# First sigmoid batch prepared between the softmax layer's experts, and an early choice of the two best experts for 24 of 32 token tiles

### What is the reference?

```
x = x + softmax_attention(layernorm(x), ctx, ctx)     # 16 heads of 16
x = x + ffn(layernorm(x))                             # per batch: one of 8 experts, 256 -> 512 -> 256, then Wo
# layer 1, attention: q from layernorm(x), k and v from ctx
qh = layernorm_per_head(q @ Wq.T, gq, bq) * D ** -0.5
kh = layernorm_per_head(k @ Wk.T, gk, bk)
x = x + (sigmoid(qh @ kh.T) @ vh) @ Wp.T + bp
# layer 1, mixture: routing of all 4096 tokens
logits = layernorm(x) @ Wr + br
top_vals, top_idx = top_k(logits, 2)
w = softmax(top_vals)
key_mat = where(flat_idx == arange(8)[:, None], w_flat, -1e30)
kv, ki = top_k(key_mat, cap)                          # each expert keeps its cap best tokens
... gather, two matmuls with gelu, gate, scatter-add, residual, layernorm
```

### What does the change do?

The preparation of batch 0 leaves the sigmoid block. A class `FirstSigmoidBatch` does it between the experts of batches 3 to 7, in buffers and PSUM banks of the softmax attention; the stacks are allocated outside both blocks so that they outlive the first. Weights and constants of the sigmoid layer are fetched and set at experts 1 and 2 instead of at the end. The choice of the two best experts becomes a class `TwoBest`, used twice: for tiles 0 to 23 on VectorE in the last sigmoid batch, for tiles 24 to 31 at the start of the mixture; two sigmoids replace the exponential and the division. The diff, cut:

```diff
--- before.py
+++ after.py
+        attention = FirstSigmoidBatch(
+            nc, x, ident, minus_half, later, stacks=(q_stack[1], k_stack[1]), proj=values, square=v_ones[1], deviations=sums,
+            rest=oT, parts=(ctxT, xT), xn=xn, xT=(wq, wk), small=(stats, moments, var_eps, rstd), banks=(ps_a, ps_max[0]))
...
             for b in range(1, B - 1):
                 ffn.fetch_weights(sp, b + 1)
-            sp.wait_ge(pv_ready, A_WEIGHTED)
-            later.fetch(sp, io)
+                if b + 1 == 2:
+                    sp.wait_ge(pv_ready, A_WEIGHTED)
+                    later.fetch(sp, io)
+            for k in range(4):
+                attention.stack(sp, k)
+            for landed in later.stacked:
+                sp.wait_ge(landed, 192)
...
+            def prepared(b):
+                if b == 3:
+                    attention.evacuate(act, later.KEYS0)
+                    attention.evacuate(act, later.KEYS1)
+                elif b == 4:
+                    attention.evacuate(act, later.XT0)
+                    attention.evacuate(act, later.XT1)
+                elif b == 5:
+                    attention.evacuate(act, later.QUERIES0)
+                    attention.evacuate(act, later.QUERIES1)
+                    attention.evacuate(act, later.VARIANCES)
+                elif b == 7:
+                    attention.v_tiles(act, 0)
+                    attention.v_tiles(act, 1)
+
             for b in range(B):
-                ffn.activations(act, b)
+                ffn.activations(act, b, prepared)
...
-                if b == B - 2:
+                if b == 1:
                     pool.wait_ge(pv_ready, A_WEIGHTED)
                     later.set_constants(nc)
+                if b == 3:
+                    attention.invert_deviation(pool)
+                if b == 6:
+                    for k in range(4):
+                        attention.remainder(pool, k)
+                        attention.third(pool, k)
...
+                if b == 6:
+                    attention.scale(dve, 0)
+                    attention.scale(dve, 1)
                 ffn.output(dve, b - 1)
                 if b in (1, 3):
                     ffn.policy_step(dve, 1, {1: 0, 3: 4}[b])
-            dve.wait_ge(pv_ready, A_WEIGHTED)
-            later.centre_weights(nc, dve)
+                if b == 2:
+                    dve.wait_ge(pv_ready, A_WEIGHTED)
+                    later.centre_weights(nc, dve)
+                if b == 3:
+                    dve.wait_ge(ffn.x_done, 2)
+                    attention.statistics(dve)
+                    attention.centre(dve)
+                if b == 5:
+                    attention.invert_std(dve)
+                if b == 6:
+                    attention.second(dve, 0)
+                    attention.scale(dve, 2)
+                    attention.second(dve, 1)
+                    attention.scale(dve, 3)
+                    attention.second(dve, 2)
+                    attention.second(dve, 3)
...
+                if b == 3:
+                    attention.prepare(pe, later.KEYS0)
+                elif b == 4:
+                    attention.prepare(pe, later.XT0)
+                elif b == 5:
+                    attention.prepare(pe, later.QUERIES0)
+                    attention.prepare(pe, later.QUERIES1)
+                elif b == 6:
+                    attention.spread(pe, 0)
+                    attention.spread(pe, 1)
+                elif b == 7:
+                    attention.prepare(pe, later.V0)
+                    attention.prepare(pe, later.V1)
                 ffn.outputs(pe, b - 1)
                 if b == 2:
                     ffn.policy_matmul(pe, 1, 1)
+                elif b == 3:
+                    attention.prepare(pe, later.KEYS1)
+                elif b == 4:
+                    attention.prepare(pe, later.XT1)
+                elif b == 5:
+                    attention.prepare(pe, later.VARIANCES)
+                elif b == 6:
+                    attention.spread(pe, 2)
+                    attention.spread(pe, 3)
                 ffn.down(pe, b)
                 if b + 1 < B:
+                    if b in (3, 4, 5):
+                        pe.wait_ge(later.a_empty, {3: later.KEYS1, 4: later.XT1, 5: later.VARIANCES}[b] + 1)
+                    elif b == 6:
+                        pe.wait_ge(later.d_empty, 4)
                     ffn.transpose_x(pe, b + 1)
...
+        between(b)
...
+class FirstSigmoidBatch:
...
+    def stack(self, sp, k):
+        of = self.of
+        _, is_q, c = of.PROJ[k]
+        dst = self.q_stack if is_q else self.k_stack
+        for part, ready in enumerate((of.part0, of.part1, of.part2)):
+            sp.wait_ge(ready, k + 1)
+            for j in range(PAIRS):
+                if (Q_PARTS if is_q else K_PARTS)[j] == part:
+                    sp.dma_start(dst[HD * j:HD * (j + 1), HC * c:HC * (c + 1), :], self.parts[k % 2][:, part, :]
+                                 ).then_inc(of.stacked[k % 2], 16)
...
+    def evacuate(self, act, item):
+        of = self.of
+        act.wait_ge(of.a_ready, item + 1)
+        if item in (of.XT0, of.XT1):
+            self.nc.scalar.copy(self.xT[item - of.XT0], self.bank(item)[:]).then_inc(of.a_empty, 1)
+        elif item == of.VARIANCES:
+            self.nc.scalar.activation(self.head_std, self.bank(item)[:], ACT.Sqrt, bias=of.eps[:, 0:1]).then_inc(of.a_empty, 1)
+        else:
+            k = [i[0] for i in of.PROJ].index(item)
+            self.nc.scalar.copy(self.proj[:, k, :], self.bank(item)[:]).then_inc(of.squared, 1)
+            self.nc.scalar.activation(self.square[:, k, :], self.bank(item)[:], ACT.Square).then_inc(of.a_empty, 1)
+    def v_tiles(self, act, t):
+        of = self.of
+        act.wait_ge(of.a_ready, of.V0 + t + 1)
+        if t == 0:
+            act.wait_ge(of.v_consts, 4)
+        for odd in range(2):
+            ins = self.nc.scalar.copy(
+                of.v_pad[0][:, 2 * t:2 * t + 2, :, odd, HD * odd:HD * (odd + 1)],
+                self.bank(of.V0 + t)[:].rearrange("p (t h o d) -> p t h o d", t=2, h=HC, o=2)[:, :, :, odd, :])
+            ins.then_inc(of.squared if odd == 0 else of.a_empty, 1)
+    def invert_deviation(self, pool):
+        pool.wait_ge(self.of.var_ready, 1)
+        self.nc.gpsimd.tensor_tensor(self.rstd[:], self.var_eps[:], self.minus_half[:], ALU.pow).then_inc(self.of.rstd_ready, 1)
+    def remainder(self, pool, k):
+        pool.wait_ge(self.of.part0, k + 1)
+        if k >= 2:
+            pool.wait_ge(self.of.part2, k - 1)
+        self.nc.gpsimd.tensor_tensor(self.rest[:, k % 2, :], self.proj[:, k, :], self.parts[k % 2][:, 0, :], ALU.subtract
+                                     ).then_inc(self.of.rest_ready, 1)
+    def third(self, pool, k):
+        pool.wait_ge(self.of.part1, k + 1)
+        self.nc.gpsimd.tensor_tensor(self.parts[k % 2][:, 2, :], self.rest[:, k % 2, :], self.parts[k % 2][:, 1, :], ALU.subtract
+                                     ).then_inc(self.of.part2, 1)
+    def statistics(self, dve):
+        V, of = self.nc.vector, self.of
+        for t in range(NT):
+            V.bn_stats(self.stats[:, t, :], self.x[:, t, :]).then_inc(of.stats_ready, 1)
+        dve.wait_ge(of.stats_ready, NT)
+        V.memset(self.var_eps[:], EPS).then_inc(of.moments_ready, 1)
+        for t in range(NT):
+            V.bn_aggr(self.moments[:, t, :], self.stats[:, t, :]).then_inc(of.moments_ready, 1)
+        dve.wait_ge(of.moments_ready, NT + 1)
+        V.tensor_tensor(self.var_eps[:], self.moments[:, :, 1], self.var_eps[:], ALU.add).then_inc(of.var_ready, 1)
+    def centre(self, dve):
+        dve.wait_ge(self.of.rstd_ready, 1)
+        for t in range(NT):
+            self.nc.vector.tensor_scalar(self.xn[:, t, :], self.x[:, t, :], self.moments[:, t, 0:1], self.rstd[:, t:t + 1],
+                                         ALU.subtract, ALU.mult).then_inc(self.of.xn_ready, 1)
+    def invert_std(self, dve):
+        V, of = self.nc.vector, self.of
+        dve.wait_ge(of.a_empty, of.VARIANCES + 1)
+        V.reciprocal(self.head_rstd, self.head_std).then_inc(of.inverted, 1)
+        dve.wait_ge(of.inverted, 1)
+        V.tensor_copy(self.rstd_high, self.head_rstd).then_inc(of.inverted, 1)
+        dve.wait_ge(of.inverted, 2)
+        V.scalar_tensor_tensor(self.head_std, self.rstd_high, of.not_first, self.head_rstd, ALU.mult, ALU.add
+                               ).then_inc(of.inverted, 1)
+        dve.wait_ge(of.inverted, 3)
+        V.tensor_copy(self.rstd_next, self.head_std).then_inc(of.inverted, 1)
+        dve.wait_ge(of.inverted, 4)
+        V.scalar_tensor_tensor(self.rstd_parts, self.rstd_next, of.is_third, self.head_std, ALU.mult, ALU.add
+                               ).then_inc(of.head_rstd_ready, 1)
+    def scale(self, dve, k):
+        V, of = self.nc.vector, self.of
+        is_q = of.PROJ[k][1]
+        dve.wait_ge(of.d_ready, k + 1)
```

(201 more changed lines are left out.)

58 lines of the change are left out of this document (20 added, 38 removed).

### What does the profiler show before the change?

One profiled execution on the slowest core, in us unless ns is written; L12 is line 12 of the kernel. 1 busy time (PEld: TensorE's weight loads), 2 busy tenths in 40 slices (PEclk: granted clock), 3 DMA queues, 4 the chain that ended last, 5 costly groups with the idle time before them and its releaser, 6 DMA issues. The chain is left out here.

```text
span 1694.5 us, 23171 instructions
## 1 busy us (share of the span) xinstructions
PE 1448.3 (85%) x6906; PEld 687.2 (41%) x6906; DVE 906.6 (54%) x2098; ACT 801.0 (47%) x1455; POOL 484.3 (29%) x463
## 2 busy tenths in 40 slices
PE   3999998999899989998599989989992069999994
PEld 1232433323233325554223333333331048877773
DVE  2878777686777754432444335434426822233194
ACT  1365555464555662322487767767770021112260
POOL 3213122120303013240321122122211035556565
PEclk8799999898999999999799999999995579999997
DMA  8636163452617021120664575467435014445552
GB/s 140 137 57 84 39 71 58 53 75 42 78 28 84 23 61 52 52 91 13 87 66 76 83 87 77 75 81 90 72 53 178 6 32 112 112 115 148 137 185 86
DMA packets 130830, 135.52 MB, mean 80 GB/s; under 512 B 20574, under 2 KB 118246, under 8 KB 130726
## 3 DMA queue, kind: packets, MB, share of 16 engines
q1 hardware_dynamic: 121798, 120.33, 39.4%
q0 software_dynamic: 7920, 13.12, 3.7%
q10 hardware_dynamic: 1008, 0.92, 0.2%
HBM read 54.61 MB, written 24.64 MB: 47 GB/s over the span
## 5 line engine op out<-in xcount | busy, mean ns | idle before, releaser
L513 DVE TENSOR_REDUCE a_neg_max<-a_max 128x1 f32<-128x512 f32 x512 | 325.1, 681 | 99.2 <-PE a_max L696 93.1
L347 ACT ACTIVATE arena<-a_score 128x512 f32<-128x512 f32 x512 | 280.6, 598 | 201.2 <-PE a_score L717 195.3
L1453 ACT ACTIVATE c_probs<-c_score 128x512 f32<-128x512 f32 x512 | 268.3, 621 | 79.0 <-PE c_score L1744 63.0
L696 PE MATMUL a_max<-a_k_stack,a_q_stack 97*128 97x512 bf16 x512 | 207.3, 407 | 32.7 <-DVE a_neg_max L513 17.4
L717 PE MATMUL a_score<-a_q_stack,a_k_stack 100*128 100x512 bf16 x512 | 201.5, 397 | 20.2 <-DMA a_q_stack<-a_neg_rows 12.7
L1744 PE MATMUL c_score<-c_q_stack,c_k_stack 96*128 96x512 bf16 x512 | 156.0, 388 | 34.2 <-DMA c_q_stack<-c_parts 22.1
L2591 PE MATMUL e_ps_y<-d_w,e_hT 128*128 128x256 f32 x640 | 141.5, 383 | 3.8 <-DVE e_y L2482 3.0
L731 PE MATMUL a_pv<-arena,a_v_ones 128*32 128x512 f32 x1024 | 143.2, 633 | 0.2 <-ACT a_sums L328 0.2
L2576 PE MATMUL e_ps_h<-e_xT,d_w 128*128 128x320 f32 x512 | 142.1, 439 | 0.5 <-ACT e_xT L2362 0.5
L2369 ACT ACTIVATE e_hT<-e_ps_h,d_b 128x640 f32<-128x640 f32 x64 | 50.7, 793 | 191.4 <-PE e_ps_h L2576 191.4
L1758 PE MATMUL c_pv<-c_probs,arena 128*32 128x512 f32 x1024 | 139.1, 615 | 0.0
(11 more groups left out here) (357 smaller groups left out, 1971.5 us busy)
## 6 DMA issues: line engine op xcount, KB each, us to landing
d_w<-mw SPq DMA_DIRECT2D x16, 1024.0 KB, 7.5
a_k_stack<-a_parts SPq DMA_DIRECT2D x96, 128.0 KB, 4.3
a_q_stack<-a_parts SPq DMA_DIRECT2D x96, 128.0 KB, 6.2
c_k_stack<-c_parts SPq DMA_DIRECT2D x96, 128.0 KB, 5.5
c_q_stack<-c_parts SPq DMA_DIRECT2D x96, 128.0 KB, 7.5
a_q_stack<-fw SPq DMA_DIRECT2D x16, 512.0 KB, 4.1
a_ctxT<-ctxT SPq DMA_DIRECT2D x8, 512.0 KB, 3.8
a_values<-a_sums SPq DMA_DIRECT2D x128, 32.0 KB, 2.0
```

The source lines that it names most:

```text
L347: nc.scalar.activation(probs[:, kc, hh, :], ps_score[hh % 2][:], ACT.Exp, scale=SCALE).then_inc(probs_ready, 1)
L513: nc.vector.tensor_reduce(neg_max[:, (v // HG) % 2, s, v % HG:v % HG + 1], ps_max[(4 * v + s) % MX_RING][:], AX.X, ALU.max, negate=True).t ...
L696: nc.tensor.matmul(ps_max[(4 * v + s) % MX_RING][:], q_stack[par][0:K_MAX, v, s * P:(s + 1) * P], k_stack[par][0:K_MAX, v, :], start=True, ...
L1453: nc.scalar.activation(probs[:, kc, hh, :], ps_score[hh][:], ACT.Sigmoid, scale=SCALE).then_inc(probs_ready, 1)
```

### What were the times without the change?

| what | value |
|---|---|
| time, median of 3 (lowest to highest) | 1695.38 us (1687.7 to 1697.1) |
| the profiled execution, time / span | 1696.28 us / 1694.5 us |
| granted TensorE clock, mean | 0.93 |
| busy, share of the span: TensorE | 1448.3 us, 85% |
| VectorE | 906.6 us, 54% |
| ScalarE | 801.0 us, 47% |
| GpSimd | 484.3 us, 29% |

### Did it help?

Run time went down by 1.3%.

The changed kernel takes 1679.06 us (median of 7, 1664.44 to 1681.85) against 1697.1 us for the kernel before, run again beside it (median of 7, 1687.7 to 1707.44). The ratio is 0.9867 with a 95% interval of 0.9838 to 0.9895: 1.3% faster. Single runs of one kernel differ by up to 1.2%, so single stages are compared in the traces, between marks that both kernels have. The profiled execution after has a span of 1680.1 us; with 1681.85 us it is the slowest of its seven.

A forecast was written before the change was run, and what follows sets the result against it. TensorE was taken to bound the expert stage, and nothing the hole behind it by throughput. The hole gives 38.1 - 14.4 - 4 = about 20 us, the choice 4.5: 1695.4 - 20 - 4.5 = about 1671 us, range 1661 to 1681.

The forecast's parts named there:

- the hole before the sigmoid layer: Between last expert and first sigmoid score: a serial chain of 38.1 us is emptied, giving about 20 us net.
- That TensorE pays its work in full among the experts: Between the experts, where TensorE has no room: the chain's moved matmuls cost about 14.4 us.
- 2 us of waits: Batch 6 of the experts: TensorE waits for VectorE's second pair of splits, which need a stacking transfer first; 2 us allowed.
- That the rest of the chain hides: Between the experts: VectorE and ScalarE are half idle, each step gets about 19 us, so most of their work hides.
- The feared outcome: Among the experts: in-order queues return 38.1 us as stalls, plus 14.4 of matmuls, about 1705 us; chance of slower 0.03.
- The 2 us for entering the new block: At the start of the sigmoid block: 2 us allowed for entering it and a function table.
- That the early choice is free in the last batch because VectorE prepares nothing more there: Last sigmoid batch: 24 early tiles fall where VectorE prepares nothing more; no cost was set against the 4.5 us saved.
- The 4.5 us forecast for the mixture: Start of the mixture: choosing for 8 of 32 tiles takes about 5.5 us instead of 10.1, saving 4.5 us.

### Why the prediction held in its total and missed in one step

The forecast was 1671 us, within 1661 to 1681; measured were 1679.06 us, near the upper end. The total fell inside the range because its largest term was right; one term that was counted as a gain gave nothing, and the width of the range took that up. About 24.5 us were forecast to go; against the kernel before in the same series (1697.1 us) 18.0 went.

**The main cause of the gain is the hole before the sigmoid layer.** From the end of the last expert to the first score, 37.4 us passed before the change (38.1 in the forecast, which counted in the last addition of 0.69 us), in which a serial chain ran with TensorE busy for 14.4 us. After it 0.5 us pass. The experts, where TensorE was busy 95% of the time, became 14.8 us longer. With only this part of the change, and the whole choice of experts left in the mixture, the kernel took 1676.79 us, ratio 0.9863 (0.9822 to 0.9905): no different from the full change, whose ratio is 0.9867 (0.9838 to 0.9895). That kernel still has the new form of the choice, worth 1.1 us in its trace.

**That TensorE pays its work in full among the experts: right.** Forecast were 14.4 us and 2 us of waits. TensorE's busy time there rose by 13.4 us, and one new wait of 1.5 us appeared in batch 6, where it was expected, behind VectorE's own wait of 4.4 us for a stacking transfer. With the matmuls of keys, queries and values done twice, 10.3 us of work, the experts took 177.5 us instead of 167.2, both at a granted clock of 1.00.

**That the rest of the chain hides: right.** VectorE got 17.5 us more work in that stage and ScalarE 10.1 (after it they were busy for 45% and 31% of it), and the stretch grew only by TensorE's part and that wait. The feared outcome, in which the in-order queues give the 38 us back as stalls (1705 us), did not come: of TensorE's waits among the experts only that one was new.

**The 2 us for entering the new block: right in size, wrong in kind.** The entry took half a microsecond. But the context of the second batch was still fetched at the block's start, and TensorE waited 2.45 us for it, and ran at a granted clock of 0.50 for 5 us behind; the hole had hidden that transfer. With this context fetched during the experts the wait was gone and the first batch took 85.3 us instead of 89.9; that the whole kernel gains by it is not shown (1678.5 us).

**That the early choice is free in the last batch because VectorE prepares nothing more there: wrong.** This is the step that failed. The 4.5 us forecast for the mixture came (5.0 measured, 10.13 to 5.14), but the stretch between the last two logits inside the sigmoid stage grew from 43.89 to 49.79 us. VectorE had spare time in the batch, but not at that place: fourteen operations were put at the batch's start, ahead of a copy that TensorE needs. The copy came 6.1 us later, and TensorE waited 2.46 us for it and 1.16 us for rows that came late behind it; most of the rest is TensorE's work at a lower clock. In the kernel with those matmuls done twice, with the same wait of 2.46 us and the clock at 1.00, the stretch took 47.96 us, so the place alone cost 4.1 us and the lower clock of the other execution some 1.8. With the same operations put behind the copy and the rest of the batch's critical VectorE work, the stretch took 44.25 us, as the forecast had assumed. That kernel took 1670.8 us; that this is the forecast's total is in part chance, as its ratio to the kernel before, 0.9831 (0.979 to 0.9871), overlaps the changed kernel's.

### What carries over to other kernels?

Work that fills an idle stretch is not free when the engine that gets it bounds the place it moves to; count that engine's busy time there and take it off; here, apart from one wait of 1.5 us, it was all that was charged in the traces. For an engine with slack, ask not how much it has in the stage but what stands behind the new work in its queue, and who waits for that. Look also at what the idle stretch used to hide, such as a transfer that was issued at its start.

### What did the runs show of the hardware that was not expected?

The early choice ran slower beside GpSimd's additions. Two VectorE operations with two inputs, on 128x192 numbers, took 1.02 and 0.68 us while GpSimd worked (1212.97 to 1216.87 us in the changed kernel) and 0.36 us each where the choice stood later in the batch and GpSimd was idle. An operation with one input and a constant took 0.58 us there and 0.26 here, a reduction, also with one input, 0.62 and 0.61. From the first operation of the choice to the seventh 4.21 us passed instead of 2.65. GpSimd's four additions took 2.77 us beside the choice, 2.42 where the choice stood later. The Trainium skill, on the page "SBUF — State Buffer" in the section "SBUF: two separate sides", says that VectorE and GpSimd take a shared pair of ports in turns, each holding it for a whole instruction, when VectorE reads two SBUF inputs and GpSimd's instruction reads SBUF. The trace agrees in kind: the operations with two inputs stretched, from 0.36 to 1.02 and 0.68 us, and the reduction did not.

TensorE's clock fell after a short wait in one execution and not in another. The windows of the changed kernel around its wait of 2.46 us for the copy that stands behind the early choice (us, then the busy us and instructions of TensorE, its weight loads, VectorE, ScalarE and GpSimd, then the granted clock, the DMA share and GB/s):

```profile
1218.20:1221.00 2.80, 0.59 (x6) 0.10 (x2) 2.59 (x7) 1.93 (x6) 0.00 (x0) 1.00 1.14 126
1221.00:1226.00 5.00, 4.75 (x18) 2.32 (x18) 0.89 (x2) 1.44 (x3) 0.00 (x0) 0.66 0.22 23
```

After 2.8 us in which TensorE worked for 0.59, the mean granted clock was 0.66, so part of the stretch ran at the lower of the two levels, 1.2 GHz. Eight matmuls that take 1.89 us at the full clock took 2.81. In the kernel that does the matmuls of the preparation twice, TensorE waited 2.46 us for the same copy, and the clock stayed:

```profile
1221.90:1224.70 2.80, 0.34 (x3) 0.01 (x1) 2.56 (x6) 2.18 (x6) 0.00 (x0) 1.00 1.15 129
1224.70:1229.70 5.00, 5.00 (x26) 3.17 (x27) 0.69 (x1) 2.27 (x5) 0.00 (x0) 1.00 0.12 15
```

Among the experts it is the same: behind the wait of 1.5 us in batch 6 the changed kernel's clock fell to 0.66 for 5 us, and in four other kernels with the same preparation, with waits of 1.3 to 1.4 us at that place, it stayed at 1.00. A short wait can therefore cost more than its length in one execution and no more than it in the next; what decides is not shown.
